# Scores in 32-row groups, the value minimum moved to VectorE, and the final sum of a routed language-model block shared by VectorE and ScalarE

**Profiler page.** One profiled execution on the slowest core, in us unless ns is written; L12 is line 12 of the kernel. 1 busy time (PEld: TensorE's weight loads), 2 busy tenths in 40 slices (PEclk: granted clock), 3 DMA queues, 4 the chain that ended last, 5 costly groups with the idle time before them and its releaser, 6 DMA issues. The chain is left out here.

```text
span 473.3 us, 12111 instructions
## 1 busy us (share of the span) xinstructions
PE 354.2 (75%) x2936; PEld 290.9 (61%) x2937; DVE 301.0 (64%) x1312; ACT 239.0 (50%) x581; POOL 283.1 (60%) x338
## 2 busy tenths in 40 slices
PE   2264655646669999999998556999999999999200
PEld 1163554536545456666665326999999999999100
DVE  6723333233335889999996544777777677777197
ACT  0122122222322899888884333777777777777000
POOL 5777777777500224878788770666666566666460
PEclk9996757766886999999996557999999999999755
DMA  2265646465490000111111111333232232210293
GB/s 72 67 193 162 170 136 185 120 183 160 139 250 2 1 2 19 43 41 43 40 35 48 52 57 46 91 92 89 76 85 76 80 83 80 58 40 7 66 355 112
DMA packets 52969, 43.28 MB, mean 91 GB/s; under 512 B 7606, under 2 KB 49346, under 8 KB 52942
## 3 DMA queue, kind: packets, MB, share of 16 engines
q1 hardware_dynamic: 40558, 26.03, 19.7%
q0 software_dynamic: 8160, 14.84, 10.8%
q10 hardware_dynamic: 4224, 2.10, 1.5%
HBM read 30.15 MB, written 14.81 MB: 95 GB/s over the span
## 5 line engine op out<-in xcount | busy, mean ns | idle before, releaser
L417 POOL DMA_INDIRECT results<-row_mem,pair_i x95 | 93.3, 982 | 67.9 <-issue 65.1
L371 POOL DMA_INDIRECT grams_mem<-in_L_tok_emb,ids x96 | 91.8, 956 | 32.9 <-issue 27.6
L671 PE MATMUL bank<-row_mem,att_mem 128*128 128x128 f32 x760 | 102.2, 278 | 0.0
L671 PEld LDWEIGHTS bank<-row_mem,att_mem 128*128 128x128 f32 x760 | 94.1, 195 | 0.2
L1192 DVE SCALAR_TENSOR_TENSOR gramsT_mem<-bank,att_mem,gramsT_mem 128x128 f32<-128x128 f32 x190 | 57.9, 346 | 42.4 <-ACT gramsT_mem L822 39.6
L822 ACT ACTIVATE gramsT_mem<-bank,att_mem 128x128 f32<-128x128 f32 x190 | 59.5, 364 | 49.7 <-PE bank L671 49.7
L408 POOL DMA_INDIRECT regions<-row_mem,slot x64 | 62.8, 981 | 18.9 <-issue 14.3
L685 PE MATMUL bank<-wd,gramsT_mem 128*128 x380 | 63.5, 290 | 0.0
L830 ACT ACTIVATE att_mem<-wgu_mem 128x516 f32 x95 | 60.0, 632 | 0.5 <-issue 0.4
L481 PE MATMUL bank<-ident,grams_mem 128*128 128x128 f32 x96 | 20.9, 378 | 46.6 <-DMA grams_mem<-in_L_tok_emb,ids 46.4
L685 PEld LDWEIGHTS bank<-wd,gramsT_mem 128*128 128x128 f32 x380 | 49.9, 192 | 1.5
(11 more groups left out here) (238 smaller groups left out, 617.2 us busy)
## 6 DMA issues: line engine op xcount, KB each, us to landing
grams_mem<-regions SPq DMA_DIRECT2D x95, 66.0 KB
wgu_mem<-in_L_ffn_Wg SPq DMA_DIRECT2D x16, 256.0 KB, 2.9
wgu_mem<-in_L_ffn_Wu SPq DMA_DIRECT2D x16, 256.0 KB, 3.3
wd<-in_L_ffn_Wd SPq DMA_DIRECT2D x16, 256.0 KB, 4.0
wgu_mem<-results SPq DMA_DIRECT2D x8, 512.0 KB, 7.4
regions<-pad_row SPq DMA_DIRECT2D x1, 2112.0 KB, 11.7
out_h<-h_all ACTq DMA_DIRECT2D x8, 256.0 KB, 2.6
grams_mem<-in_L_tok_emb,ids POOLq DMA_INDIRECT x96, 2.8
```

What stands on the lines that cost most here:

```text
L371: pool.indirect_dma_start(grams[:, u, t, n, :], None, emb[n], bass.IndirectOffsetOnAxis(ap=ids[:, b * TPB + t, n:n + 1], axis=0))\
L417: pool.indirect_dma_start(results, bass.IndirectOffsetOnAxis(ap=pair_i[:, u, :], axis=0), yy[:, u % YR, :], None, bounds_check=NPAIR - 1, ...
L671: last = pe.matmul(bank[u % 2][:, c * P:(c + 1) * P], wr[:, u % WR, c * P:(c + 1) * P], xgT[:, u % 2, :], start=True, stop=True)
```

**Starting point.**

- time, median of 3: 474.38 us (473.29 to 474.83)
- the profiled execution's own time: 475.17 us
- its span in the trace: 473.3 us
- busy: TensorE, VectorE, ScalarE, GpSimd: 354.2, 301.0, 239.0, 283.1 us
- mean granted TensorE clock: 0.856 of full speed
- attention and routing, roughly: up to 284 us
- expert tiles, roughly: 284 to 445 us
- final sum: from 445.7 us to the end

**Reference program.**

```python
def _ngram_embed(byte_sequence, table, n):          # ids: rolling hash of n tokens
    emb = table[ids]
    out = jnp.zeros((B, S, table.shape[1]), dtype=table.dtype)
    c = n // 2
    return out.at[:, c:c + emb.shape[1]].set(emb)
combined = jnp.concatenate([_ngram_embed(x, t, n) for t, n in zip(tables, (2, 3, 4))], axis=-1)
h = jnp.einsum('bsk,dk->bsd', combined, proj_w) + proj_b          # x: 16 x 256 tokens, C = 128

def spike(x):
    return jnp.floor(jnp.clip(x, 0.0, 4.0) + 0.5)
def attn(x):                                                       # H = 8 heads of hd = 16
    qkv = jnp.einsum('bnc,dc->bnd', spike(x), Wqkv)
    qkv = (qkv - mu) * jax.lax.rsqrt(var + EPS) * gamma + beta     # mu, var over all tokens
    qkv = qkv.reshape(B, N, 3, H, hd).transpose(2, 0, 3, 1, 4)
    q, k, v = spike(qkv[0]), spike(qkv[1]), spike(qkv[2])
    attn = spike(jnp.einsum('bhnd,bhmd->bhnm', q, k))
    out = jnp.einsum('bhnm,bhmd->bhnd', attn, v) * scale
    out = out.transpose(0, 2, 1, 3).reshape(B, N, C)
    return jnp.einsum('bnc,dc->bnd', spike(out), Wproj) + bproj

def ffn(x):                                                        # E = 32 experts, H = 128, I = 256
    probs = jax.nn.softmax(x @ Wgate + bgate, axis=-1)
    router_w, sel = jax.lax.top_k(probs, 2)
    comb = (jax.nn.one_hot(sel, E, dtype=x.dtype) * router_w[..., None]).sum(axis=1)
    # acc = sum over e of comb[:, e] * ((silu(x @ Wg_e + bg_e) * (x @ Wu_e + bu_e)) @ Wd_e + bd_e)

h = h + attn(layernorm(h))
h = h + ffn(layernorm(h))
```

**Patch.** Each score matmul reads 32 rows of the keys and queries (two heads) instead of 64, so two masked copies of the queries are made instead of four. The minimum of the values and their spreading into `veo` goes from GpSimd to one VectorE instruction. One cast in the routing is left out. At the end the results lie in DRAM so that each partition's share of a group is 4 KB in one piece; ScalarE scales the second result of each token, VectorE adds the first one scaled and then the second, and SyncE's queue stores; GpSimd has no part in the sum.

```diff
--- before.py
+++ after.py
@@ -49,7 +49,6 @@
 BIG = 1.5 * 2.0 ** 23
 FG = 4
 NFG = NT // FG
-POOL_GROUPS = (2, 5)
 
 
 EARLY = (4, 7)
@@ -129,7 +128,7 @@
         part_i = sb("part_i", [P, 1], I32)
         part_f = sb("part_f", [P, 1], F32)
         head_i = sb("head_i", [P, 1], I32)
-        head = sb("head", [P, 4], F32)
+        head = sb("head", [P, 2], F32)
         upper = sb("upper", [P, 1], F32)
         o_scale = sb("o_scale", [P, 1], F32)
         eps = sb("eps", [P, 1], F32)
@@ -199,9 +198,14 @@
         ki = sb("ki", [P, 2, S], I16)
         vi = sb("vi", [P, 2, TPB, C], I16)
 
-        qh = gramsT_mem[:, 0:4 * S].bitcast(BF16).rearrange("p (v j s) -> p v j s", v=2, j=4)
+        qh = gramsT_mem[:, 0:2 * S].bitcast(BF16).rearrange("p (v j s) -> p v j s", v=2, j=2)
         kT = sb("kT", [P, 2, S], BF16)
-        veo = sb("veo", [P, 2, 2, TPB, C], BF16)
+        VEO = 2 * TPB * C
+        VSTEP = TPB * C + 16
+        veo_mem = sb("veo_mem", [P, 2, 2 * VSTEP], BF16)
+        veo = veo_mem[:, :, 0:VEO].rearrange("p v (a t c) -> p v a t c", a=2, t=TPB)
+        veo_own = veo_mem[:, :, :].rearrange("p v (a x) -> p v a x", a=2)[:, :, :, 0:TPB * C]\
+            .rearrange("p v a (g x) -> p v a g x", x=32)[:, :, :, :, 0:16]
         att_mem = sb("att_mem", [P, 2 * ROUNDS * 4 * S], BF16)
         att = att_mem[:, :].rearrange("p (v r i a n) -> p v r i a n", v=2, r=ROUNDS, i=2, a=2)
         o_bias = sb("o_bias", [P, 2], F32)
@@ -214,7 +218,6 @@
         lg = sb("lg", [P, TPB, NE + 8], F32)
         lg_all = sb("lg_all", [P, NT, NE + 8], F32)
         topi = sb("topi", [P, TPB, 8], U32)
-        topf = sb("topf", [P, TPB, TOPK], F32)
         chosen = sb("chosen", [P, 2, TPB, TOPK, NE], F32)
         picks = sb("picks", [P, 2, TPB, NE], BF16)
         seen = sb("seen", [P, 2, TPB, NE], BF16)
@@ -331,9 +334,14 @@
 
             for u in range(XR):
                 sp.wait_ge(sem(f"y_sent{u}"), 16 * len(range(u, NTILE, XR)))
-            res = results.rearrange("(t p k) c -> p t k c", k=TOPK, p=P)
+            res = results.rearrange("(g p t k) c -> g p (t k c)", k=TOPK, p=P, t=FG)
             for g in range(NFG):
-                sp.dma_start(y_fin[:, g], res[:, g * FG:(g + 1) * FG]).then_inc(sem(f"fin_in{g}"), 16)
+                sp.dma_start(y_fin[:, g].rearrange("p t k c -> p (t k c)"), res[g]).then_inc(sem(f"fin_in{g}"), 16)
+            o = out.rearrange("b (t p) c -> p (b t) c", p=P)
+            for g in range(NFG):
+                sp.wait_ge(sem("fin_made"), g + 1)
+                sp.dma_start(o[:, g * FG:(g + 1) * FG, :], h_all[:, g * FG:(g + 1) * FG, :]).then_inc(sem("out_written"), 16)
+            sp.wait_ge(sem("out_written"), 16 * NFG)
 
 
         @block.gpsimd
@@ -351,7 +359,7 @@
             pool.memset(pad_row[:, C:C + 1], NO_PAIR).then_inc(sem("pad_made"), 1)
             pool.iota(part_i[:, :], pattern=[[0, 1]], base=0, channel_multiplier=1).then_inc(sem("iotas"), 1)
 
-            pool.iota(number[:, :], pattern=[[TOPK * P, NT]], base=0, channel_multiplier=TOPK,
+            pool.iota(number[:, :], pattern=[[TOPK * P * FG, NFG], [TOPK, FG]], base=0, channel_multiplier=TOPK * FG,
                       allow_small_or_imprecise_dtypes=True).then_inc(sem("iotas"), 1)
             pool.iota(iota_e[:, :], pattern=[[1, NE]], base=0, channel_multiplier=0,
                       allow_small_or_imprecise_dtypes=True).then_inc(sem("iotas"), 1)
@@ -385,15 +393,6 @@
                     pool.tensor_copy(row[:, w, :, C:C + 1],
                                      number[:, bass.ds(b * TPB, TPB)].rearrange("p (t a) -> p t a", a=1))\
                         .then_inc(sem("numbered"), 1)
-                b, v = s, u % 2
-                if live(b):
-                    hold(pool, sem("v_read"), b + 1)
-                    hold(pool, sem("attended"), b - 1)
-                    vh = vi[:, v].rearrange("p t (g a d) -> p (t g) a d", a=2, d=16)
-                    for par in range(2):
-                        dst = veo[:, v, par].rearrange("p t (g a d) -> p (t g) a d", a=2, d=16)
-                        last = pool.tensor_scalar(dst[:, :, par, :], vh[:, :, par, :], CAP, None, ALU.min)
-                    last.then_inc(sem("v_made"), 1)
                 b = s - 4
                 if live(b):
 
@@ -419,22 +418,6 @@
                     bounds_check=NPAIR - 1, oob_is_err=False).then_inc(sem(f"y_sent{u}"), 16)
 
             steps(pool, 0, 4, 11, XR, NTILE - 1, collect)
-
-
-            pool.wait_ge(sem("weights_made"), 1)
-            done = 0
-            for g in POOL_GROUPS:
-                pool.wait_ge(sem(f"fin_in{g}"), 16)
-                hg = h_all[:, g * FG:(g + 1) * FG, :]
-                for k in range(TOPK):
-                    w = w12[:, k, g * FG:(g + 1) * FG].rearrange("p (t a) -> p t a", a=1).to_broadcast([P, FG, C])
-                    pool.tensor_tensor(y_fin[:, g, :, k, :], y_fin[:, g, :, k, :], w, ALU.mult)\
-                        .then_inc(sem("fin_made_pool"), 1)
-                    pool.wait_ge(sem("fin_made_pool"), done + 1)
-                    pool.tensor_tensor(hg, hg, y_fin[:, g, :, k, :], ALU.add).then_inc(sem("fin_made_pool"), 1)
-                    done += 2
-                    if k < TOPK - 1:
-                        pool.wait_ge(sem("fin_made_pool"), done)
 
 
         @block.tensor
@@ -547,11 +530,11 @@
                 for half in range(2):
 
                     after(pe, sem(f"att_made{half}"), 4 * b + (q - 1))
-                    g = half * (P // 2)
+                    g = 32 * (2 * half + i)
                     for par in range(2):
                         last = pe.matmul(bank[2 * half + i][:, par * S:(par + 1) * S],
-                                         kT[g:g + P // 2, v, c * P:(c + 1) * P], qh[g:g + P // 2, v, 2 * i + par, :],
-                                         start=True, stop=True)
+                                         kT[g:g + 32, v, c * P:(c + 1) * P], qh[g:g + 32, v, par, :],
+                                         start=True, stop=True, tile_position=(g, 0))
                     last.then_inc(sem(f"scored{half}"), 1)
 
             def attend(s, u):
@@ -834,14 +817,13 @@
             steps(act, -2, 4, 11, XR, NTILE - 1, expert_tile)
 
 
-            o = out.rearrange("b (t p) c -> p (b t) c", p=P)
+            act.wait_ge(sem("weights_made"), 1)
             for g in range(NFG):
-                if g in POOL_GROUPS:
-                    act.wait_ge(sem("fin_made_pool"), 2 * TOPK * (POOL_GROUPS.index(g) + 1))
-                else:
-                    act.wait_ge(sem("fin_made"), TOPK * (g + 1 - sum(q < g for q in POOL_GROUPS)))
-                act.dma_start(o[:, g * FG:(g + 1) * FG, :], h_all[:, g * FG:(g + 1) * FG, :]).then_inc(sem("out_written"), 16)
-            act.wait_ge(sem("out_written"), 16 * NFG)
+                act.wait_ge(sem(f"fin_in{g}"), 16)
+                for t in range(FG):
+                    last = act.activation(y_fin[:, g, t, 1, :], y_fin[:, g, t, 1, :], ACT.Copy,
+                                          scale=w12[:, 1, g * FG + t:g * FG + t + 1])
+                last.then_inc(sem("second_scaled"), 1)
 
 
         @block.vector
@@ -885,7 +867,7 @@
             dve.memset(seen[:, :, :, :], 0.0)
             take_ids(0)
             push(hsh[:, 1, :], hsh[:, 0, :], 1)
-            dve.memset(veo[:, :, :, :, :], 0.0)
+            dve.memset(veo_mem[:, :, :], 0.0)
             dve.memset(picks[:, :, :, :], 0.0)
             take_ids(1)
             push(hsh[:, 2, 1:], hsh[:, 1, 0:P], 1)
@@ -902,8 +884,8 @@
             dve.tensor_tensor(region_lo[:, :], region0[:, :], region_hi[:, :], ALU.subtract)
 
             chain(dve.tensor_copy(part_f[:, :], part_i[:, :]))
-            chain(dve.tensor_scalar(head_i[:, :], part_i[:, :], 48, None, ALU.bitwise_and))
-            for j in range(4):
+            chain(dve.tensor_scalar(head_i[:, :], part_i[:, :], 16, None, ALU.bitwise_and))
+            for j in range(2):
                 dve.tensor_scalar(head[:, j:j + 1], head_i[:, :], 16.0 * j, None, ALU.is_equal)
             chain(dve.tensor_scalar(upper[:, :], part_f[:, :], float(P // 2), None, ALU.is_ge))
             chain(dve.tensor_scalar(o_scale[:, :], upper[:, :], -0.5, 0.25, ALU.mult, ALU.add))
@@ -1085,28 +1067,34 @@
                 if live(b):
                     dve.wait_ge(sem("qk_read"), b + 1)
                     after(dve, sem("scored1"), 4 * (b - 1))
-                    for j in range(4):
+                    for j in range(2):
                         dve.tensor_scalar(qh[:, v, j, :], qi[:, v, :], CAP, head[:, j:j + 1], ALU.min, ALU.mult)
                     dve.tensor_scalar(kT[:, v, :], ki[:, v, :], CAP, None, ALU.min).then_inc(sem("qk_made"), 1)
                 if live(s):
                     att_lower(s, u % 2, 3)
+                b, v = s, u % 2
+                if live(b):
+                    dve.wait_ge(sem("v_read"), b + 1)
+                    after(dve, sem("attended"), b - 1)
```

(33 more changed lines are left out.)

**After the run.** New time over old: 0.9746, so faster.

| | before | after |
|---|---|---|
| time, median | 474.61 us (473.29 to 474.89, 4 runs) | 462.01 us (461.23 to 463.86, 4 runs) |
| ratio, 95% interval | | 0.9746 (0.9711 to 0.9780) |
| span of the profiled execution | 473.3 us | 459.4 us |
| first scatter to the end of the last one (attention) | 99.3 us | 95.1 us |
| first result load to the end | 27.6 us | 20.9 us |

The kernel is 2.5% faster. In the profiles the span is 13.9 us shorter. It came in three places: 2.9 us ahead of the first scatter (183.87 us before, 180.93 us after), 4.3 us between the first and the last scatter, and 6.7 us behind the first result load. The expert tiles did not change (162.5 us from the last scatter to the first result load in both).

A forecast was written before the change was run, and what follows sets the result against it. It took VectorE and GpSimd, both full, to bound attention, and VectorE the tail, slowed while GpSimd worked. 474.4 us less 6.5 in attention and 6.3 in the final sum gave 461.6 us, range 456 to 467.

The forecast's parts named there:

- The final sum: Tail: eight groups at 1.8 us of VectorE, ScalarE scaling beside it, end near 464.3 instead of 470.6 us: 6.3 us less.
- GpSimd's lag in attention: Attention: without the two minima GpSimd's block falls from 6.8 to about 5.6 us, so its lag of about 3.6 us goes.
- VectorE's step: Attention: two masked copies and a cast less, one minimum more; about 0.2 us a step, 3 us over some 15 steps.
- The drain of scatters: End of attention: GpSimd's remaining scatters, at 1.27 us each, stay as they were.
- The attention terms: Attention: VectorE's shorter steps, 3 us, and GpSimd's lag of about 3.6 us, written as 6.5 us together.
- The strongest way to slower: Attention: 32-row score matmuls no longer overlap, about 1.0 us more a step, 16 in all, 478 us; chance of slower 0.03.

**Why the prediction was right, and where it was not.**

The forecast was 461.6 us, range 456 to 467; 462.01 us was measured, and a second set of runs of the two kernels had 464.13 us beside 475.48 us. The main cause is that GpSimd no longer works beside VectorE in the final sum and ScalarE takes a share of it, and that GpSimd no longer falls behind VectorE in attention: 6.7 us of the gain is in the final sum, and of the 4.3 us in attention (from the first scatter of a batch's rows to the end of the last) 2.6 us are GpSimd's lag and 1.7 us VectorE's shorter step. The new final sum alone, on the kernel before, took 467.56 us beside 475.91 us; the kernel after with the minimum of the values back on GpSimd took 466.68 us in that same comparison.

**The final sum: forecast 6.3 us.** It said that eight groups at 1.8 us (four multiply-adds, one addition) would replace 20.9 us of VectorE. The trace has groups of 1.78 us and 14.6 us of VectorE work (442.10 to 456.66 us), so 6.3 us; the first load lands 0.4 us earlier on top. (The forecast's own terms, 20.9 less 14.4 us, give 6.5.) Its reason, that eight of VectorE's operations took 9.66 us instead of 2.20 because GpSimd worked at the same time, is shown: with all of the sum on VectorE and GpSimd out, none of 64 multiply-adds took over 352 ns, where before one took 1418 ns, and the stretch was 24.2 us instead of 27.6, although VectorE did two more groups. The slow stretch began and ended within 0.3 us of GpSimd's work (452.82 to 462.58 us). So 3.4 us of the gain are GpSimd's absence with the earlier first load (0.4 us), and the other 3.3 us are ScalarE's share. The Trainium skill, SBUF — State Buffer, "Who interferes with whom", has a VectorE instruction with two SBUF inputs contend with a GpSimd instruction that reads SBUF, since the second input comes through the read interface they share. The trace agrees: 1418 ns at most for an operation of 346 ns, beside GpSimd operations of 1.04 to 1.26 us.

**GpSimd's lag in attention: forecast 3.6 us.** It said that GpSimd, with a block of 6.8 us against VectorE's 6.6, falls behind step by step, by about 3.6 us, and that this lag goes. The direction is shown: with the minimum back on GpSimd the scatters of the eleventh batch began 4.1 us behind the slots that VectorE works out for them, and the stage took 4.9 us longer, 0.9 of them in one scatter that took 1.94 us instead of 0.96. The size was off: the lag went from 3.6 to 1.05 us and not to zero, since the first scatter of a batch always comes about 1 us behind its slots (1.13 us even for the very first batch, before any lag): 2.6 us.

**VectorE's step: forecast 0.2 us over some 15 steps, 3 us.** This is the term that was most mis-sized. In the ten steps from the first batch's slots to the eleventh's the step went from 6.64 to 6.47 us, 1.7 us in all. The five steps ahead of them got longer: from the first eviction of scores to the first slots the kernel took 30.0 us before and 30.35 us after. The minimum of the values on VectorE accounts for that: with it back on GpSimd the same stretch took 29.6 us, so two masked copies fewer gain 0.4 us there, of some 2.1 us of work, and the minimum costs 0.7 us. And part of the saved work became waiting: VectorE's idle time for score matmuls ahead of its evictions rose by 3.5 us, from 5.5 to 9.0 us over the stage, where the work taken off was about 4.3 us (16 steps with 0.42 us of copies and 0.07 us of a cast less and 0.22 us of a minimum more).

**The drain of scatters: forecast unchanged.** From the eleventh batch's first scatter to the end of the last it took 30.5 us in both. It is unchanged only because VectorE hands over its slots in time. With four masked copies back and the minimum on VectorE it took 32.4 us, GpSimd waiting 0.93 and 1.40 us for slots. There VectorE had waited 1.92 us for the last score matmuls, and TensorE's granted clock had fallen to 0.50 some 3.9 us before they were evicted; in the changed kernel it fell 2.5 us after that, and the wait was 0.36 us.

**The sum.** The attention terms, 3 and 3.6 us, came to 6.5 us as written (they add to 6.6). Measured were 4.3 us from the first scatter on, and 3.9 us from the first eviction of scores on (130.5 and 126.6 us), which counts the first five steps too. The forecast still met the first time, 12.6 us below before, in part by luck: the profiled execution had its first scatter 2.9 us earlier, where the prediction had put nothing but a share of its shorter steps. Most of that was TensorE's granted clock between 140 and 150 us, 0.79 and then 1.00 in one profile of the changed kernel and 0.50 and 0.66 in another, whose first scatter was at 183.48 us, nearly as late as before (183.87, at 0.50 and 0.59). With the same attention and a clock of 1.00 it was at 178.69 us in a third. The second set of runs, 11.35 us below before, is near what the traces give at a like clock: 4.3 + 6.7 + the 0.4 us that is left ahead of the first scatter = 11.4 us. The clock of most of those runs in that stretch is not known, so the close match is in part luck too.

**The strongest way to slower did not come.** Had the score matmuls on 32 rows no longer overlapped, the time would have been 478 us by the forecast. They cost no more than before: four of them take 0.39 us where four on 64 rows took 0.40, and one takes 268 ns at the median against 269. The Trainium skill, TensorE: Matmul & The Clock Gate, "Part 3: Packing small matmuls — row/col tiling", says that matmuls at different tile positions run concurrently. The rows agree as far as they go, as a pair of row groups does here no worse than a pair of halves.

**The two parts of the attention change, one by one.** The times in us, each from one execution:

| | first scatter of the first batch to that of the eleventh | from there to the end of the last scatter |
|---|---|---|
| before | 68.9 | 30.5 |
| before, with the new final sum alone | 69.0 | 31.4 |
| two masked copies, minimum on GpSimd | 68.6 | 31.4 |
| minimum on VectorE, four masked copies | 66.3 | 32.4 |
| both (after) | 64.6 | 30.5 |

Three further profiles with the attention of the kernel after have 64.6 and 30.3 to 30.5 us. Up to the eleventh batch, fewer copies alone gain 0.3 us, since GpSimd's pace of 6.9 us a batch stays; the minimum moved alone gains 2.6 us, GpSimd's lag, while VectorE's step stays at 6.64 us; both gain 4.3 us, 1.4 more than the two one by one. In the second column, both 31.4 have one scatter of 1.8 to 1.9 us in them instead of 0.96, and the 32.4 has the wait for TensorE at the lower clock. So over the whole stage (99.3 us before, 98.7 with the minimum moved alone) it is not shown that moving the minimum alone gains little.

What stays open: why only 0.4 us of the copies' saving shows in the first five steps, what holds TensorE when VectorE waits 9.0 us for it, and whether the four masked copies had a part in the clock falling ahead of the last scores. No run took a wait of TensorE away.

**What to carry to other kernels.**

Where two engines both run full in a loop, write down the period of each and the lag at the end; what relieving the slower one alone is worth is at most that lag (here 2.6 us), relieving the faster one alone is worth little (here 0.3 us), and work taken from both at once is worth more than the two changes one by one (here 4.3 us). Count a saving per step only for the steps in which that engine is the limit, and take off what its next wait (here TensorE's scores) gives back. Before a difference of a few us is put on a change, compare the granted clock of the same stretch in both traces. Where VectorE sets the end, keep GpSimd's elementwise work off the same stretch, even if it takes a quarter of the load: look for a duration far over the median (1418 against 346 ns) in the instructions of one line.

**What the runs showed of the hardware.**

- The granted clock of TensorE in one short stretch differed between executions of the same program (0.50 or 0.79 of full speed in 140 to 145 us), and moved everything behind it by 2.5 us (first eviction at 152.0 against 149.4 us); with the same code up to there it was 1.00 in a third execution, and the first eviction came at 147.2 us. Ahead of that stretch TensorE had been at 1.00 from 130 to 137 us in all eight traces, with 3.6 to 4.3 us of work in these 7. One profile of each kernel would have put this on the change's account.
- TensorE's granted clock fell to 0.50 near the end of attention in every trace. Where it fell behind the last eviction of scores, VectorE waited 0.34 to 0.61 us ahead of that eviction; in the two traces where it fell ahead of it (two masked copies with the minimum on GpSimd, and four with it on VectorE), 1.43 and 1.92 us.
- Four GpSimd row scatters cost 5.1 us of GpSimd per batch (0.96 us each and 0.30 us between them) in every kernel here, and were the whole pace of the last 30.5 us of attention where the slots came in time. Single ones took up to 1.94 us in some executions.
- Pieces of 4 KB instead of 1 KB in a 512 KB load made the first one land in 3.54 instead of 3.95 us, and the eight issues took 3.8 instead of 7.2 us; it did not show in the time, since the sum was slower than the loads.
